# One VectorE product for two scan states, over two PSUM banks, in a Mamba and mixture-of-experts kernel

**Profile.** How to read it: one execution, slowest core, us unless ns; L and a number is a source line. 1 busy time by engine, 2 the same in 40 slices (tenths; PEclk the granted TensorE clock), 3 DMA queues, 4 the chain that set the end, 5 groups by cost and what they waited for, 6 DMA issues and landing times. The chain is left out here.

```text
span 2226.5 us, 18705 instructions
## 1 busy us (share of the span) xinstructions
PE 1926.7 (87%) x5143; PEld 881.5 (40%) x5143; DVE 1385.3 (62%) x1896; ACT 851.1 (38%) x1372; POOL 1051.2 (47%) x923
## 2 busy tenths in 40 slices
PE   8846778779788796589999994999999999999997
PEld 2211233334233242134444442545445555555553
DVE  6799999889889989678888886563311111111100
ACT  5746555546464543555655551110011111111111
POOL 0057776666676665777777775110651110111111
PEclk9968799899899998599999997899999999999999
DMA  5098300302303102558769666212656665666554
GB/s 198 25 310 193 151 10 13 149 15 78 121 13 118 48 10 113 189 212 310 282 221 353 237 217 226 72 57 86 215 161 183 183 181 165 170 186 173 181 164 150
DMA packets 102626, 341.64 MB, mean 153 GB/s; under 512 B 16944, under 2 KB 17968, under 8 KB 84480
## 3 DMA queue, kind: packets, MB, share of 16 engines
q1 hardware_dynamic: 89008, 312.09, 40.8%
q0 software_dynamic: 13520, 28.40, 5.8%
HBM read 276.53 MB, written 65.74 MB: 154 GB/s over the span
## 5 line engine op out<-in xcount | busy, mean ns | idle before, releaser
L608 POOL TENSOR_TENSOR work<-work,big 128x512 f32<-128x512 f32 x512 | 654.3, 1284 | 225.6 <-DVE bank L661 224.4
L511 PE MATMUL bank<-work,ident 128*128 128x512 f32 x936 | 530.8, 679 | 205.0 <-DVE work L641 165.6
L661 DVE TENSOR_TENSOR_SCAN bank<-bank,work 128x512 f32<-128x512 f32 x512 | 624.9, 1221 | 97.2 <-POOL work L608 49.7
L570 ACT ACTIVATE bank<-work,An 128x512 f32<-128x512 f32 x512 | 347.9, 690 | 322.6 <-DVE work L641 321.1
L511 PEld LDWEIGHTS bank<-work,ident 128*128 128x128 f32 x936 | 173.0, 208 | 509.7 <-DVE work L641 344.0
L641 DVE TENSOR_TENSOR work<-bank,big 128x512 f32<-128x512 f32 x512 | 343.9, 672 | 9.4 <-PE bank L511 9.2
L1717 PE MATMUL bank<-Y,big 128*128 128x512 f32 x528 | 257.9, 592 | 0.0
L1555 POOL DMA_INDIRECT out_rows<-Y,meta x39 | 61.3, 1571 | 374.1 <-ACT Y L1229 273.4
L1252 DVE SCALAR_TENSOR_TENSOR work<-work,bank 128x352 f32<-128x352 f32 (+1 forms) x62 | 35.9, 579 | 302.0 <-ACT work L1242 302.0
L1018 PE MATMUL bank<-W,work 128*128 128x512 f32 x384 | 191.7, 603 | 0.0
L1731 PE MATMUL bank<-big,W 128*128 128x512 f32 x352 | 168.3, 592 | 0.0
(11 more groups left out here) (248 smaller groups left out, 2367.1 us busy)
## 6 DMA issues: line engine op xcount, KB each, us to landing
big<-bc_d SPq DMA_DIRECT2D x64, 1024.0 KB, 6.7
work<-gate SPq DMA_DIRECT2D x39, 704.0 KB, 4.2
work<-up SPq DMA_DIRECT2D x39, 704.0 KB, 4.1
W<-gate SPq DMA_DIRECT2D x23, 1024.0 KB, 4.9
W<-up SPq DMA_DIRECT2D x23, 1024.0 KB, 5.1
W<-down SPq DMA_DIRECT2D x23, 1024.0 KB, 5.4
work<-down SPq DMA_DIRECT2D x39, 512.0 KB, 3.7
work<-xs_d SPq DMA_DIRECT2D x62, 256.0 KB, 4.8
```

Source lines behind the costliest of these rows:

```text
L511: nc.tensor.matmul(YS[:, :], ident[:, :], hC[ring(g * NS + u[0])], start=v == 0, stop=v == len(units[g]) - 1).then_inc(sum_done, 1)
L570: nc.scalar.activation(H[i % 4][:, :], delta[g % 2], ACT.Exp, scale=An[vb // B][:, g % NJ, i:i + 1]).then_inc(dA_done, 1)
L608: nc.gpsimd.tensor_tensor(dBu[i % 2], du[g % 2], Bb[:, i, :], ALU.mult).then_inc(dBu_done, 1)
L661: nc.vector.tensor_tensor_scan(H[i % 4][:, :], H[i % 4][:, :], dBu[i % 2], 0.0, ALU.mult, ALU.add).then_inc(scan_done, 1)
```

**Old kernel.**

| | before |
|---|---|
| time, median of 3 runs | 2226.2 us (2221.89 to 2227.01) |
| span of the profiled execution | 2226.5 us |
| VectorE busy over the span | 1385.3 us, 62% |
| TensorE busy over the span | 1926.7 us, 87% |
| ScalarE, GpSimd busy over the span | 851.1 us, 1051.2 us |
| VectorE busy from 300 to 600 us, in the scan | 270.36 of 300 us |
| VectorE busy from 1130 to 1300 us, late in the scan | 145.97 of 170 us |
| VectorE busy from 1600 us to the end | 82.71 of 626 us |

**Computes.**

```python
def step(state, xs):
    d_t, B_t, C_t, u_t = xs
    dA = jnp.exp(d_t[..., None] * A)
    state = state * dA + (d_t * u_t)[..., None] * B_t[:, None, :]
    y_t = jnp.einsum('ben,bn->be', state, C_t)
    return (state, y_t)
...
y = y + D[None, :, None] * u
y = y * jax.nn.silu(z)
...
x = x + _L0_xattn_ref(ctx_1024, _layernorm(x, axis=-1), ...)
x = x + _L0_ffn_ref(_layernorm(x, axis=-1), ...)
x = x + _L1_xattn_ref(ctx_1024, _layernorm(x, axis=-1), ...)
x = x + _L1_ffn_ref(_layernorm(x, axis=-1), ...)
```

**Modification.** The product with C of two neighbouring states becomes one VectorE instruction over 1,024 elements in two neighbouring banks. It is issued after the scan of every even step, for the two steps before it. ScalarE now waits for the product of the whole pair, TensorE for the pair's product, and VectorE, before it overwrites the four product buffers, for TensorE's sum of both. The dBu buffers become three. To find the room for that, the small projections are laid out anew: B and C rows and delta rows go to two tiles of `xds` by two ScalarE copies instead of one.

```diff
@@ buffers
-        xds = sb("xds", [P, B, L])
+        xds = sb("xds", [P, 2, L])
+        extra = sb("extra", [P, 2 * 512])
...
-        dBu = [wk(4), wk(5)]
-        expo, logp, poly = wk(9), wk(10), wk(11)
+        dBu = [wk(4), wk(5), extra[:, 512:1024]]
+        expo, logp, poly = extra[:, 0:512], wk(10), wk(11)
...
-        bank = [ctx.enter_context(nc.psum_tensor(f"bank{i}", [P, 512], F32)) for i in range(8)]
+        states_ps = ctx.enter_context(nc.psum_tensor("bank_states", [P, 4 * 512], F32))
+        bank = [states_ps[:, 512 * i:512 * (i + 1)] for i in range(4)]
+        bank += [ctx.enter_context(nc.psum_tensor(f"bank{i}", [P, 512], F32)) for i in range(4, 8)]
@@ projections, scalar
-                    nc.scalar.copy(xds[0:48, b, :], XD[0:48, :]).then_inc(xds_done, 1)
+                    nc.scalar.copy(xds[of_batch(b, 2 * NS), 1, :], XD[0:2 * NS, :])
+                    nc.scalar.copy(xds[of_batch(b, NR), 0, :], XD[2 * NS:48, :]).then_inc(xds_done, 1)
@@ scan_stage
-            hC = [wk(6), wk(7), wk(8), wk(19)]
+            hC = work[:, 6 * 512:10 * 512]
...
-            y_at = [2 if paired(g) else 1 for g in range(GROUPS)]
+            y_at = [3 if paired(g) else 2 for g in range(GROUPS)]
...
-                return max(u[-1] + (3 if len(u) == 2 else 1), when(g, v - 1) if v else y_at[g] + 2)
+                return max(u[0] // 2 * 2 + (5 if len(u) == 2 else 2), when(g, v - 1) if v else y_at[g] + 2)
@@ scan_stage, tensor
-                        pe.wait_ge(hC_done, g * NS + u[0] + 1)
-                    nc.tensor.matmul(YS[:, :], ident[:, :], hC[ring(g * NS + u[0])], start=v == 0,
+                        pe.wait_ge(hC_done, (g * NS + u[0]) // 2 + 1)
+                    nc.tensor.matmul(YS[:, :], ident[:, :], product(u[0]), start=v == 0,
@@ scan_stage, scalar
-                    at_least(act, hC_done, s - 3)
+                    at_least(act, hC_done, s // 2 - 1)
@@ scan_stage, gpsimd
-                    at_least(pool, scan_done, s - 1)
-                    nc.gpsimd.tensor_tensor(dBu[i % 2], du[g % 2], Bb[:, i, :], ALU.mult).then_inc(dBu_done, 1)
+                    at_least(pool, scan_done, s - 2)
+                    nc.gpsimd.tensor_tensor(dBu[s % 3], du[g % 2], Bb[:, i, :], ALU.mult).then_inc(dBu_done, 1)
...
-                        if i == 9:
+                        if i == (10 if paired(g) else 9):
                             pool_poly(pool, g + 1)
@@ scan_stage, vector
-                dve.wait_ge(scan_done, s + 1)
...
-                nc.vector.tensor_tensor(hC[ring(s)], H[i % 4][:, :], Cb[:, i, :], ALU.mult).then_inc(hC_done, 1)
+                dve.wait_ge(scan_done, s + 2)
+                if s >= 4:
+                    dve.wait_ge(sum_done, summed(s - 3))
+                h = s % 4 * 512
+                nc.vector.tensor_tensor(hC[:, h:h + 1024], states_ps[:, h:h + 1024],
+                                        Cb[:, i:i + 2, :].rearrange("p n l -> p (n l)"), ALU.mult).then_inc(hC_done, 1)
...
-                    nc.vector.tensor_tensor_scan(H[i % 4][:, :], H[i % 4][:, :], dBu[i % 2], 0.0,
+                    nc.vector.tensor_tensor_scan(H[i % 4][:, :], H[i % 4][:, :], dBu[s % 3], 0.0,
                                                  ALU.mult, ALU.add).then_inc(scan_done, 1)
-                    if s:
-                        dve_hC(dve, s - 1)
+                    if s and s % 2 == 0:
+                        dve_hC(dve, s - 2)
```

More of the change, by code:

```diff
@@ L142, in program, with of_batch @@
         dtwT = sb("dtwT", [P, D])
-        xds = sb("xds", [P, B, L])
+        xds = sb("xds", [P, 2, L])
+        extra = sb("extra", [P, 2 * 512])
+        def of_batch(b, rows):
+            return slice(P // B * b, P // B * b + rows)
         cw = [sb(f"cw{k}", [P, NJ, NTAP]) for k in range(2)]
@@ L246, in sync @@
                         sp.dma_start(t_sb[k][:, :], mix[k][t_d]).then_inc(late_in[k], 16)
-                sp.wait_ge(pad0, 4)
-                sp.dma_start(dtwT[0:NR, :], mix[0]["dt_proj"]).then_inc(late_in[0], 16)
+                for b in range(B):
+                    sp.dma_start(dtwT[of_batch(b, NR), :], mix[0]["dt_proj"]).then_inc(late_in[0], 16)
                 sp.dma_start(X[:, :, :], x.rearrange("(t p) d -> p t d", p=P)).then_inc(x_in, 16)
@@ L256, in sync @@
                     sp.wait_ge(xds_done, n + 1)
-                    sp.dma_start(bc_d[b + k * B], xds[NR:NR + 2 * NS, b, :]).then_inc(x1_out if k else bc_out[b], 16)
+                    sp.dma_start(bc_d[b + k * B], xds[of_batch(b, 2 * NS), 1, :]).then_inc(x1_out if k else bc_out[b], 16)
                     if k == 1:
-                        sp.dma_start(dt1_d[b], xds[0:NR, b, :]).then_inc(x1_out, 16)
+                        sp.dma_start(dt1_d[b], xds[of_batch(b, NR), 0, :]).then_inc(x1_out, 16)
             def tensor(pe, mid):
@@ L293, in gpsimd @@
             def gpsimd(pool):
-                nc.gpsimd.memset(dtwT[:, :], 0.0).then_inc(pad0, 1)
-                nc.gpsimd.memset(xds[:, :, :], 0.0).then_inc(pad0, 1)
+                nc.gpsimd.memset(wk(16), 0.0).then_inc(pad0, 1)
             def scalar(act, mid):
@@ L307, in tanh @@
                     nc.scalar.activation(cth[j % 2], cv[j % 2], ACT.Tanh).then_inc(th_done, 1)
-                act.wait_ge(pad0, 4)
+                act.wait_ge(pad0, 3)
                 act.wait_ge(chain, 4)
@@ L328, in scalar @@
                         for i in range(2):
-                            act.wait_ge(late_in[i], (64, 48)[i])
+                            act.wait_ge(late_in[i], (48 + 16 * B, 48)[i])
                             nc.scalar.activation(An[i][:, :, :], An[i][:, :, :], ACT.Exp).then_inc(expa, 1)
@@ L376, in free @@
                     eng.wait_ge(xp_done, 2 * B * NJ)
+                if name == "sp zeros":
+                    eng.wait_ge(pad0, 3)
                 if name == "sp W":
@@ L385, in free @@
                     eng.wait_ge(xds_done, B + 1)
-                    eng.wait_ge(late_in[0], 64)
+                    eng.wait_ge(late_in[0], 48 + 16 * B)
                 if name == "act":
@@ L406, in scan_stage @@
             H, YS = bank[0:4], bank[4]
-            hC = [wk(6), wk(7), wk(8), wk(19)]
-            side.y_done = y_done
+            hC = work[:, 6 * 512:10 * 512]
+            side.y_done, side.zeroed = y_done, zeroed
             def paired(g):
@@ L419, in scan_stage, with product, summed @@
             pairs0 = [sum(len(ps) for ps in pairs[:g]) for g in range(GROUPS + 1)]
-            y_at = [2 if paired(g) else 1 for g in range(GROUPS)]
[L422 to L431, removed]
+            y_at = [3 if paired(g) else 2 for g in range(GROUPS)]
+            def product(s):
+                return hC[:, s % 4 * 512:(s % 4 + 1) * 512]
+            def summed(s):
+                return sums0[s // NS] + 1 + next(v for v, u in enumerate(units[s // NS]) if s % NS in u)
             def when(g, v):
                 u = units[g][v]
-                return max(u[-1] + (3 if len(u) == 2 else 1), when(g, v - 1) if v else y_at[g] + 2)
+                return max(u[0] // 2 * 2 + (5 if len(u) == 2 else 2), when(g, v - 1) if v else y_at[g] + 2)
             def steps():
@@ L450, in zeros @@
                 def zeros(k):
-                    src = xds[P // 2:P, 0, :].unsqueeze(1).broadcast_to([P // 2, 2 * moes[k].tiles, D])
-                    sp.dma_start(xs_d[k].rearrange("(t p) d -> p t d", p=P // 2), src).then_inc(zeroed, 16)
+                    src = wk(16).unsqueeze(1).broadcast_to([P, moes[k].tiles, D])
+                    sp.dma_start(xs_d[k].rearrange("(t p) d -> p t d", p=P), src).then_inc(zeroed, 16)
                 def u1(b):
@@ L469, in loads @@
                         sp.wait_ge(dBu_done, g * NS + i + 1)
-                        sp.wait_ge(hC_done, g * NS + i + 1)
+                        sp.wait_ge(hC_done, (g * NS + i + 1) // 2)
                         if vb < B - 1:
@@ L474, in loads @@
                     if g == 0 and i < 2:
+                        if i == 0:
+                            free(sp, "sp zeros")
                         zeros(i)
@@ L482, in loads @@
                         sp.wait_ge(dt_done, NJ * B)
-                        sp.dma_start(dtwT[0:NR, :], mix[1]["dt_proj"]).then_inc(dt1_in, 16)
-                        sp.dma_start(xds[0:NR, :, :], dt1_d.rearrange("b r l -> r b l")).then_inc(dt1_in, 16)
+                        for b in range(B):
+                            sp.dma_start(dtwT[of_batch(b, NR), :], mix[1]["dt_proj"]).then_inc(dt1_in, 16)
+                            sp.dma_start(xds[of_batch(b, NR), 0, :], dt1_d[b]).then_inc(dt1_in, 16)
                     if (vb, n) == side.ROOM_BACK:
@@ L497, in dt_proj @@
                     if g == GROUPS // 2:
-                        pe.wait_ge(dt1_in, 32)
-                    nc.tensor.matmul(YS[:, :], dtwT[:, g % NJ * P:(g % NJ + 1) * P], xds[:, g // NJ % B, :],
+                        pe.wait_ge(dt1_in, 32 * B)
+                    rows = of_batch(g // NJ % B, NR)
```

(16 more changed lines are left out.)

**Outcome.** The edit cost 1.2% of the run time.

| | before | after |
|---|---|---|
| time, median | 2226.6 us | 2256.1 us (2249.5 to 2260.1) |
| ratio to before, 95% interval | | 1.0124 (1.0108 to 1.0139) |
| span of the profiled execution | 2226.5 us | 2255.2 us |
| first and last scan start | 137.4 and 1352.9 us | 140.9 and 1379.1 us |
| VectorE busy over the span | 1385.3 us | 1355.2 us |

The change makes the kernel slower by 1.2%. VectorE has 30 us less to do, and yet the stretch of the scan is 22.7 us longer (1238.2 against 1215.5 us). It also starts 3.5 us later, and what follows the scan takes 2.5 us more. (The steps of the scan end at some 1354 us before the change, not at about 1290 us.)

A forecast was written before the change was run, and what follows sets the result against it. The prediction took VectorE to bound the 512 scan steps. From 2226 us it took 15 for merged products and 25 for the third dBu buffer, and added 25 for ScalarE's stall: 2211 us, range 2184 to 2240.

The forecast's parts named there:

- third dBu buffer: In the scan: GpSimd may run one scan further ahead, giving back some 25 of VectorE's 41.4 us waiting for dBu.
- ScalarE released by the pair: Decay of a pair's even state allowed one scan ahead, not two steps: 0.8 us more stall per group, 25 us.
- two products merged into one: On VectorE: a merged product costs about 1.12 us in place of 1.18, so 256 give back about 15 us.
- VectorE is the limit in the scan: Over the 512 scan steps VectorE's waits are short beside its work: 41.4 us for dBu, 18.5 for decay, in 870.
- the Ln and its two table loads: Once a group ScalarE inserts a Ln with two table loads of 1.28 us each; one 690 ns activation still fits.
- The rival that the prediction named: ScalarE's shorter lead stalls VectorE 2 us per group, 64 us; dBu ring returns only 25; 2250 us; chance of slower 0.26.

The follow-up runs named there:

- two halves: The changed kernel with its product of 1,024 issued as two products of 512, only the second signalling; measured 2268.4 us, ratio 1.0197.

**Why the prediction was wrong.**

The prediction said 2211 us, faster; measured were 2256.1 us, 1.24% slower, outside its range of 2184 to 2240 us. The main cause is that ScalarE lost its lead over VectorE's scan. It may write the next decay into a PSUM bank only when that bank's state has been multiplied by C, and with pairs it waits for the whole pair. In a kernel with single products, making ScalarE alone wait for the pair, and nothing else, raised the time from 2223.7 to 2250.0 us, by 26.3 us. With pairs kept, but each product issued one scan earlier so that the lead came back, VectorE's waits for the decay fell from 61.2 to 14.8 us and the time from 2256.1 to 2241.7 us. Two things came on top: of the 25 us expected from the third dBu buffer, 2.0 us came, within the noise, and what else the pair moved cost 18.5 us.

Term by term, from runs that took the change apart one step after the other (each term is the difference of two medians, so another order could divide the sum differently):

| term | predicted | measured |
|---|---|---|
| third dBu buffer (with the new layout) | -25 us | -2.0 us, 2225.6 (kernel before) to 2223.7, within the noise |
| ScalarE released by the pair | +25 us | +26.3 us, to 2250.0 |
| the rest of the pair's schedule | no term | +18.5 us, to 2268.4 |
| two products merged into one | -15 us | -12.4 us, to 2256.1 |

- That VectorE is the limit in the scan: right, it is busy for 773 of 870 us there before the change.
- The merged product: right in mechanism and nearly in size. The sum went by the overlap of neighbours, 0.59 us from a product's start to the next scan's, not by its 672 ns; two halves took 1.18 us from start to start and the merged one 1.12 us. The Trainium skill's page "VectorE: DVE Perf Modes", in its section on the TRN2 errata, gives an fp32 `tensor_tensor` add of N elements (N+151)/0.96 ns; by estimate that is 691 and 1224 ns for the two lengths here. The trace agrees within 3%, with 672 and 1206 ns. By the trace's durations alone a pair would save 2 x 672 - 1206 = 138 ns and the kernel 35 us, nearly three times the 12.4 us that it did, as neighbours overlap by some 0.08 us.
- The first step that failed: "some 25 of the 41.4 us back" from the third dBu buffer. It took a short wait for dBu to mean that GpSimd lacked a buffer. With single products, the new layout and three buffers the waits from 130 to 1000 us were 40.3 us, as many as with two buffers (41.4), and one of the longest is the same 1.59 us at the same place: GpSimd stands in program order behind a norm instruction that waits for a statistic of VectorE's from that very step. A buffer gives no lead to an engine that waits for its consumer. Nearly all of the waits up to 895 us are of this kind, some half of those over the whole scan; most of the others fall where GpSimd is held up by other work of its own.
- ScalarE's stall was put at 25 us. The release by the pair, with single products, cost 26.3 us, so mechanism and size of that term held, though some luck is in the size: that kernel leaves ScalarE a lead of 1.71 us, a scan and a product, and the forecast was for one scan, 1.12 us.
- The second step that failed is a term that the sum did not have. The forecast named only the Ln and its two table loads as what the lead has to cover, and had no term for what else the pair's schedule moves: 18.5 us. The product comes one scan later still, so the lead of the even state's decay is 1.12 us where the kernel with single products released by the pair had 1.71. The preparation of delta comes a step later, onto the step of the gate's Tanh, where VectorE then waited 13.7 us that it had not waited before. The sums come in twos and later: the product's waits for them grow from 9.2 to 23.1 us over the scan, while the wait for a group's last sum falls from 6.8 to 0.7 us. How the 18.5 us divide among the three was not settled. Moving the preparation alone a step earlier again, and not the matmul that it reads, made it 20 us slower; ScalarE's waits for that matmul grew from 30.5 to 69.1 us.
- The Trainium skill's page "ScalarE: Activation LUTs" puts a table load at about 1283 ns, in the section "What ACT_TABLE_LOAD costs"; the trace has 1283 ns. The same place adds a drain of about 1380 ns to each switch; none shows here, as the Ln starts at 714.78 us, where its load ends (713.49 + 1.28 us). Ln and the return to Exp or Tanh take two loads in nearly every group (62 for 32 groups). From the first load to the next decay are 4.4 us in the place shown (713.49 to 717.88 us), more than a lead of one scan covers.
- The rival that the prediction named, ScalarE's shorter lead, is what happened, but its 2250 us came near the measured time in part by luck: it had 64 us for ScalarE's stall and 25 us back from the third buffer, and the runs showed 26.3 us for the release, 18.5 us for the rest of the schedule and 2.0 us back.

**What to carry to other kernels.**

An instruction that joins two tiles also joins their releases: before merging, list who waits for each tile and how far ahead that engine may then run, and compare this lead with its longest burst of other work, not with one instruction. Count the gain of fewer instructions from start to start, not by durations. A deeper ring of buffers helps only if its producer waits for a buffer; look in the timeline at what the producer's idle time ended with, as an in-order engine may be held by something else ahead of it.

**What the runs showed of the hardware.**

- In these traces a VectorE instruction that does not need the one ahead starts some 0.1 us before that one ends: the merged product starts at 701.75 us, the scan ahead of it ends at 700.63 + 1.20 = 701.83 us. Where it needs that scan's result, in the kernel with the product one scan earlier, it starts 0.03 us after its end (200.41 after 199.17 + 1.21 = 200.38 us).
- TensorE's sums run at either of two clock levels, and an idle time before them does not alone decide which. After the change four of them took 3.57 us from 414.45 us on, behind 2.01 us of idle time, with a granted clock of 0.54 in 414.4 to 418 us, near the lower level (1.2 GHz). Four others from 426.32 us on, behind 3.04 us of idle time, took 1.98 us at 1.00 (2.4 GHz). Over 130 to 1000 us the granted clock was 0.89 before and 0.86 after the change; what share of the 18.5 us lies in that, no run shows.
